# Two masks made ahead of the copies at a group's end, instead of none

**Profile.** How to read it: one execution, slowest core, us unless ns; L and a number is a source line. 1 busy time by engine, 2 the same in 40 slices (tenths; PEclk the granted TensorE clock), 3 DMA queues, 4 the chain that set the end, 5 groups by cost and what they waited for, 6 DMA issues and landing times. The chain is left out here.

```text
span 2696.9 us, 114554 instructions
## 1 busy us (share of the span) xinstructions
PE 2582.2 (96%) x49987; PEld 2067.9 (77%) x49987; DVE 2071.7 (77%) x7417; ACT 1564.3 (58%) x1712; POOL 177.0 (7%) x301
## 2 busy tenths in 40 slices
PE   7599999999999999999999999599999999999999
PEld 7599999999999999999999999354444445444444
DVE  4888899899899899899899899665555545555554
ACT  6688899899899899899899898231000000000000
POOL 2121011001101110011011000000000000000000
PEclk9799999999999999999999999799999999999999
DMA  7898576576567566666576112200000000000000
GB/s 116 223 145 107 88 120 96 88 124 97 90 114 111 82 121 99 93 114 105 81 126 101 52 40 64 91 1 1 1 0 0 0 0 1 8 24 31 0 31 16
DMA packets 83985, 188.85 MB, mean 70 GB/s; under 512 B 9120, under 2 KB 26528, under 8 KB 83872
## 3 DMA queue, kind: packets, MB, share of 16 engines
q0 software_dynamic: 41472, 67.13, 26.3%
q1 hardware_dynamic: 42400, 120.41, 13.5%
HBM read 371.66 MB, written 17.17 MB: 144 GB/s over the span
## 5 line engine op out<-in xcount | busy, mean ns | idle before, releaser
L638 ACT ACTIVATE MK<-SN,TB 128x1024 fp8e5<-128x1024 f32 x1328 | 1388.7, 1142 | 9.3 <-PEq L183 9.3
L566 PE MATMUL acc<-XR,MK 128*128 128x66 f16 x32768 | 1046.1, 195 | 22.7 <-DVE MK L711 15.2
L566 PEld LDWEIGHTS acc<-XR,MK 128*128 128x128 fp8e5 x32768 | 1031.6, 98 | 26.8 <-issue 26.6
L881 PE MATMUL sum<-ED,HS 128*128 128x512 fp8e5 x4096 | 890.2, 379 | 0.7 <-DVE ED L1045 0.7
L1045 DVE TENSOR_SCALAR ED<-PK 128x128 uint16 (+1 forms) x4096 | 464.3, 189 | 412.6 <-PE sum L881 412.5
L881 PEld LDWEIGHTS sum<-ED,HS 128*128 128x128 f16 x4096 | 400.8, 98 | 478.9 <-issue 4.3
L705 DVE TENSOR_TENSOR MK<-MK,AU 128x2048 uint16<-128x2048 uint16 x512 | 624.6, 1220 | 54.0 <-ACT MK L638 50.0
L690 DVE TENSOR_SCALAR MK<-SN,NT 128x1024 fp8e5<-128x1024 f32 x720 | 520.6, 748 | 0.0
L566 PE MATMUL acc<-XR,AU 128*128 128x99 f16 x8192 | 402.0, 211 | 5.1 <-issue 1.4
L566 PEld LDWEIGHTS acc<-XR,AU 128*128 128x128 fp8e5 x8192 | 386.2, 99 | 10.5 <-issue 9.4
L1029 ACT ACTIVATE OT<-sum,SC 128x512 f32<-128x512 f32 x16 | 9.7, 690 | 360.8 <-PE sum L881 360.8
(11 more groups left out here) (127 smaller groups left out, 680.9 us busy)
## 6 DMA issues: line engine op xcount, KB each, us to landing
XR<-xs SPq DMA_DIRECT2D x128, 528.0 KB, 3.7
CA<-in_adj POOLq DMA_DIRECT2D x224, 256.0 KB, 10.2
SN<-srow SPq DMA_DIRECT2D x8, 2048.0 KB, 14.5
xs<-X SPq DMA_DIRECT2D x8, 1056.0 KB, 10.1
CB<-in_adj POOLq DMA_DIRECT2D x56, 128.0 KB, 8.1
PK<-in_x SPq DMA_DIRECT2D x8, 512.0 KB, 6.1
XG<-in_x SPq DMA_DIRECT2D x8, 512.0 KB, 5.3
x<-XG SPq DMA_DIRECT2D x8, 512.0 KB, 5.7
```

What stands on the lines that cost most here:

```text
L566: return pe.matmul(acc[:, bank, col:col + rhs.free_size()], lhs, rhs, start=False, stop=False, skip_group_check=True)
L638: c = act.activation(MK[:, n % MASKS, h, :], SN[:, g % 2, h, :], ACT.Relu, bias=TB[:, n, h:h + 1], scale=BIG, saturate=False)
L881: mm = pe.matmul(acc[m][:], HS[:, n, part, :], edges, start=(opens and n == 0 and part == 0), stop=(n == NB - 1 and part == 1), skip_group ...
```

**Old kernel.**

- time, median of 3: 2700.97 us (2697.2 to 2703.7)
- the profiled execution: 2698.69 us, span 2696.9 us
- mean granted clock of TensorE: 0.984 of full speed
- busy over the span: TensorE 2582.2 us (96%), VectorE 2071.7 (77%), ScalarE 1564.3 (58%)
- attention stage: TensorE's first mask product at 115.0 us, its last at 1694.7 us
- first and last clearing of the banks: 108.9 us and 1509.7 us

**Computes.**

```python
h = jnp.einsum('ni,hid->hnd', x, W)
s_dst = jnp.einsum('hnd,hd->hn', h, a_dst)
s_src = jnp.einsum('hnd,hd->hn', h, a_src)
energy = jax.nn.leaky_relu(s_src[:, :, None] + s_dst[:, None, :], negative_slope=0.2)
energy = jnp.where(adj[None] > 0, energy, NEG_INF)
attention = jax.nn.softmax(energy, axis=-1)
h_prime = jnp.einsum('hij,hjd->hid', attention, h)
...
x = x + _L0_gnn_ref(h, adj, L0_gnn_W, L0_gnn_a)
h = jnp.maximum(_layernorm(x, axis=-1), 0.0)
x = x + _L1_gnn_ref(h, adj, ...)      # two layers: relu(h @ w_self.T + (A @ h) @ w_neigh.T)
```

**Patch.** ScalarE makes its comparisons of the next group's steps 0, 1 and 2 before its copies, where it made those of step 0 alone. VectorE makes the masks of steps 0 and 1 (and its comparisons up to step 2) before its copies, where it had made its comparisons of step 0 alone. After the last group both copy as before.

```diff
@@ ScalarE
             for g in range(OCT):
                 for n in range(NB):
                     compare(g, n)
-                    if n == 0 and g > 0:
+                    if n == 2 and g > 0:
                         copy_acc(g - 1)
@@ VectorE
                     if n % CHUNK >= 2 and q < OCT * (NB // CHUNK):
                         for b in range(4):
                             unpack(q, 4 * (n % CHUNK - 2) + b)
+                    if n == 1 and g > 0:
+                        copy_acc(g - 1)
                     if g > 0 and n in EP_AT:
                         epilogue(g - 1, EP_AT[n])
-                copy_acc(g)
+            copy_acc(OCT - 1)
             for i in range(EP):
                 epilogue(OCT - 1, i)
```

**Outcome.** New time over old: 0.994, so faster.

| | before | after |
|---|---|---|
| time, median | 2700.52 us (4 runs, 2697.2 to 2703.7) | 2685.09 us (4 runs, 2684.06 to 2685.7) |
| ratio after/before | | 0.994, 95% interval 0.9925 to 0.9956 |
| span of the profiled execution | 2696.9 us | 2683.3 us |
| TensorE busy | 2582.2 us | 2577.1 us |
| VectorE idle ahead of its first copies, 8 ends | 45.2 us | 9.9 us |

The kernel became faster by 15.4 us by the medians, and by 16.2 us by the ratio (interval 11.9 to 20.3 us). Groups are numbered 0 to 7 from here on; the prediction's "groups two to seven" are groups 1 to 6.

A forecast was written before the change was run, and what follows sets the result against it. TensorE was taken to bound the first seven groups, VectorE the first half of the last. Saved waits of 6.3 us (middle groups) and 4.9 us (last group) sum to 11.2 us: 2700.97 to about 2690 us, range 2685 to 2695.5.

The forecast's parts named there:

- the added work fits into the idle time: At group ends: VectorE's two masks (4.92 us) fit its 5.96 us idle, ScalarE's five heads (about 5.4 us) its 5.74.
- TensorE's wait ahead of the clearings: At seven group ends: copies and clearing start as before, so TensorE's wait for the last copy stays 9.9 us.
- The strongest way to the other side: At seven clearings: added work running late holds each back by 2 us, costing 14 us, about 2704 us in all.
- the last group gives the whole 4.92 us: Last group: VectorE starts 4.92 us earlier, taking 4.92 us off TensorE's 8.0 us of waits for masks.
- About 3.1 us of waits: Last group: what stays of TensorE's 8.0 us of waits for masks after the earlier start.
- the middle groups' term, 6.3 us: Groups 1 to 6: TensorE waits 6.3 us in all for masks, counted as gain on the path.
- two masks in hand should end nearly all of it: Groups 1 to 6: two masks made ahead end nearly all of TensorE's 6.3 us of waits for masks.
- the premise that TensorE bounds the first seven groups: First seven of eight groups: TensorE sets the pace and waits for almost nothing inside a group.

**Why the prediction was right for the last group and too small for the middle ones.**

**The main cause, outright.** The attention runs in eight groups of targets (0 to 7), each with 64 masks. In the middle groups (1 to 6) of the kernel before, VectorE set the pace from the end of its copies on, and TensorE waited for masks: up to the 28th mask in groups 2 to 6, and to the 4th in group 1, where a pause of TensorE of 1.94 us gave VectorE its lead. With two masks made in the time that VectorE had idled ahead of its copies, no wait for a mask is listed in these groups any more. The distance between the clearings of the banks fell from 196.9 to 194.5 us in each of groups 3 to 6, and the six middle groups together from 1184.2 to 1173.7 us. The last group fell from 185.1 to 180.2 us. That is 10.6 + 4.9 = 15.5 us. In the same two traces group 0 was 3.4 us longer and the start and the end of the kernel 1.5 us shorter, so the spans differ by 13.6 us. Over all executions the gain was 15.4 us by the medians and 16.2 by the ratio (interval 11.9 to 20.3). That 15.5 stands so near to 15.4 is partly luck.

**Right: the added work fits into the idle time.** The prediction held that VectorE's two masks and ScalarE's comparisons of five heads would fit into the 5.96 and 5.74 us that the two engines idled ahead of their copies. They left 0.91 and 0.55 us over, and TensorE's wait ahead of the clearings stayed 9.9 us over seven ends. The strongest way to the other side, copies held back by 2 us at each end, did not occur.

**Right: the last group gives the whole 4.92 us.** VectorE was to start the last group 4.92 us (two masks) further on, and all of it was to show in the time. From its clearing to its last product it went from 185.1 to 180.2 us. With the masks made ahead at this one end alone the group again took 180.2 us, and the kernel 4.3 us less (interval 1.9 to 6.8). About 3.1 us of waits were to stay there, and 3.8 to 3.9 are listed: 4.1 us of listed waits went and the group lost 4.9, which is the same gap between a wait as listed and what it costs as in the middle groups.

**Wrong: the middle groups' term, 6.3 us, was the listed idle time.** This term measured 10.6 us in the traces; with the masks made ahead at the first six ends alone the kernel took 12.7 us less (8.9 at the least). This is the step that failed: "two masks in hand should end nearly all of it" took the 6.3 us that the table of waits lists as the price. With it went the premise that TensorE bounds the first seven groups and waits for almost nothing inside them: VectorE did so up to the 28th mask in groups 2 to 6. Two things were missing from the term.
- A wait costs TensorE more than its idle. Four masks with two waits took 8.98 us from start to start, without waits 7.95 us: 1.03 us for a listed 0.72. The missing 0.3 us were counted as busy time, as a mask's products in front of a pause are drawn to the end of the last one. Waits too short to be listed came on top. In group 3, 1.4 us are listed and 2.4 were lost.
- Where something slowed TensorE itself, the table listed fewer waits, and the group was no shorter. In group 4 of before TensorE lost about 1.5 us to a drop of the clock behind its clearing, only 0.5 us of waits are listed there, and the group took 196.90 us beside 196.91 in group 3, which had no drop. What the change gives such a group is the distance to its length without VectorE's limit: 2.4 us when the clock does not fall there afterwards (194.5 us), 0.9 us when it does (196.0 us, seen in another group with the masks made ahead at the first six ends alone). The trace after the change has one such drop in groups 1 to 6, the trace before two; where they fall changed from run to run, so a part of the 10.6 us goes with that.

The clock does not explain the gain itself: groups 3 and 6 had no drop in either trace, and both fell from 196.9 to 194.5 us.

The better estimate could be made from the trace of before: four masks in a stretch without waits take 7.94 us from start to start, and in group 3 the stretches that have waits take 8.94, 8.98 and 8.27 us. That gives 1.00 + 1.04 + 0.33 = 2.4 us, where 1.4 us were listed.

The Trainium skill, page "Perfetto Trace Analysis", section "Identifying the Most-Contended Engine", holds matmul busy time for a poor measure of how close a kernel is to the roofline, since pipelined matmuls look smaller in the trace. The traces agree that it changes with the pipelining: the 256 products of four masks are 8.43 us of busy time with two waits among them, and 8.11 us in one stream. Over the span TensorE's busy time fell by 5.1 us for the same 49,987 matmuls, though some of that is the clock's.

**Where part of the gain went.** Groups 3 to 6 gained 2.4 us each, group 1 only 0.2 and group 2 only 0.9. In group 2 the clock dropped behind the clearing. TensorE's windows of the kernel after, behind the clearing at 527.53 us (length, busy, granted clock):

```profile
529.00:532.00 3.00, 3.00 (x44) 0.56 0.14 56
```

In group 1 TensorE paused for no reason that the profile names:

```profile
346.71 4.11 PE L566 MATMUL acc<-XR,MK 128*128 128x66 f16 x127 [1.95 <-issue]
352.92 4.13 PE L566 MATMUL acc<-XR,MK 128*128 128x66 f16 x128 [2.11 <-issue]
```

The kernel before has the first of these pauses too (1.94 us).

Group 0 was 3.4 us longer in the trace after than in that of before; it had 219.6 to 219.9 us with two masks ahead at six ends, at the last end and at all, and 216.5 to 217.4 us in the kernel before, with ScalarE's half alone, and with one mask, by one trace each. What sets this apart is not settled: the change first acts at group 0's end, and no run isolated it. It may be why one mask ahead ended level with two (2685.42 and 2685.09 us) though its last group was 2.5 us longer, but that is not shown: the intervals of the two gains (10.8 to 19.2 us and 11.9 to 20.3 us) are too wide to tell 2.5 us.

**What the parts of the change showed.** With ScalarE's comparisons made ahead alone the kernel took 2700.48 us (ratio 0.9999, interval 0.999 to 1.0008), so ScalarE's comparisons were not what TensorE lacked, and the gain needs VectorE's masks made ahead (VectorE's half was not run alone). With one mask ahead instead of two the middle groups were as short, 194.5 us: they need some 2.4 us of lead, and one mask gives 2.79. In the traces the second mask is worth something only in the last group, where TensorE waits for VectorE up to the 32nd mask: 182.7 us with one mask, 180.2 with two.

**What to carry to other kernels.**

Read what a wait costs from start to start of the waiting engine's work, against a stretch of the same work without waits: the listed idle was 1.4 us where the group lost 2.4.

An engine that idles at a synchronization and is behind soon after it should do its next work ahead of the synchronization, as far as the idle time holds; past the point where nothing waits for it any more, more lead brings nothing until a stage comes that it bounds.

A stretch that stays equally long while its busiest engine is slowed is paced by another one.

**What the runs showed that was not expected.**

TensorE's granted clock fell to its lower level (0.50 of full speed, 1.2 GHz) for a few microseconds behind some of the clearings and not behind others, in all six traces. Ahead of the clearings of groups 2 to 7 TensorE had waited 1.42 us for the last copy each time, with a drop behind it or without. The 64 edge products that follow then took 4.4 to 4.6 us instead of 3.09. In the kernel before this did not lengthen the group (196.90 us with it, 196.91 without), as TensorE had to wait for masks afterwards in any case; with the masks in hand it cost its full 1.5 us (196.0 us with it, 194.5 without).
